# A graph network on one core: block tables fetched by GpSimd's indirect transfers, index copies made by VectorE

## The chip, the core and the metric

One core of a Trainium2 chip runs the whole program. Its engines are TensorE (PE; its weight loads are listed apart as PEld), VectorE (DVE), ScalarE (ACT), GpSimd (POOL) and SyncE (SP). SP, ACT and POOL also issue transfers, which the core's 16 DMA engines carry. The metric is the device time of one execution in microseconds, smaller is better. A row that names POOLq, SPq or ACTq speaks of that engine's instruction queue: register work, waits and the issue of transfers.

## What is computed

Two graph networks run one after the other over N = 6250 nodes and E = 200000 edges with feature width H = 48; edges come sorted by the network's "dst". Cut to what matters:

```python
# first network: src, dst are used as (src, dst); four attention layers
gate = silu(edge_attr @ F1W + F1b) @ F2W + F2b + (emb[z[src]] * (emb[z[dst]] @ adapt)).sum(-1)
h = LN(h + segment_sum(gate * h[dst] * cw * mj, src) / segment_sum(mj, src))
for i in range(4):
    Q, K = LN(h @ Wq[i]), LN(h @ Wk[i])
    score = (Q[src] * K[dst]).sum(-1) + 0.1 * (edge_attr * Q[src][:, :40]).sum(-1) + logm[dst]
    es = exp(min(score - segment_max(score, src)[src], 20))
    aggi = segment_sum(es / segment_sum(es, src)[src] * (h[dst] @ Wm[i]), src)
    h = LN(h + leaky(concat(h, aggi) @ Wu[i]))
x = x + h
# second network: one graph convolution
h = relu(LN(x)) @ W
x = x + segment_sum(h[src] * dinv[src] * dinv[dst], dst, with self loops) + b
```

## The kernel before

**Tiling.** Nodes lie in NB = 50 blocks of NP = 125. The kernel sorts the edges by block, first of the one end and then of the other, packs four edges of one block pair into a unit, and 128 units into a group; NG = 456 groups in each of the two orders. `blk_i[k]` holds the block number of each group in order k, `unit_of[k]` the row of each of its 128 units in the other order. To look up node rows, the kernel loads the block's table of 128 rows (in three bf16 parts, tile `own`) and the group's transposed one-hot matrix (`ohT`), and TensorE multiplies them: `gather_own`, 12 matrix products for a group.

**Passes.** Every pass is a loop over the 456 groups (`run_steps`: 8 groups, a hardware loop of 8 to a turn, the rest), with tiles in U = 8 slots: group i uses slot i mod 8. In order of time:
- the scatter: 391 steps, in each of which POOL issues four indirect transfers (L1062);
- the first fetch pass: POOL copies 128 row numbers into `idx[u]` (L1174), waits for its copy and fetches 128 records (L1177); SP reads the block number, loads the block's table from `far_d` (L1151) and stores rows (L1156);
- the gate pass in the other order, not changed;
- four layers. Each ends its dense part by writing the tables `far_d` and `own_d` to memory (semaphore `n_out`). Then comes the **destination pass**: SP loads `own` from `far_d` (L1614) and the edge attributes `ea_x` (L1615) for each group, ACT's queue loads `ohT` (L1892) for the group eight on. PE multiplies into one of four banks (L1102), DVE evicts 40 columns (L1711, counted by `x_half`), ACT the other 58 (L1902, counted by `x_rows`) and stores the group's rows to `xrow_d` (L1897). Then a pair loop over 228 pairs of groups, in which POOL fetches from `xrow_d` (L1670). The pair loop is not changed but for the semaphore that counts its index copies;
- the **message pass** of the second network: SP loads `ohT` (L2135) and `own` from `own_d` (L2136), PE multiplies (L2185), DVE and ACT each cast a half (L2148, L2159), ACT stores to `msg_d`;
- the **last pass**: POOL copies row numbers (L2246), waits, and fetches 128 messages (L2249); ACT copies four columns (L2261), DVE makes one-hot matrices (L1090) and adds the sum (L2222), PE sums (L2288), ACT stores.

**What sets the order.** Each engine's program is written out by hand, and an engine runs its own in order; engines meet only at semaphores. In SP's loop of the destination pass the load of group i waits for `x_half` of group i - 8. A block number is read from SBUF into a register of SP by `value_load` (L1108), ahead of the table's load, whose address it gives:

```python
b = block_of(sp, 1, i)
sp.dma_start(own[u][:, :], of_block(far_d, b, PARTS * KW)).then_inc(rec_in[u], 16)
sp.dma_start(ea_x[u], of_group(xea_d, i)).then_inc(rec_in[u], 16)
```

Of the kernel before, what the change touches and what calls it, by code (L numbers as in the profile page):

```python
# [6 lines left out]
I32 = mybir.dt.int32  # L7
# [4 lines left out]
ds = bass.ds  # L12
# [139 lines left out]
def build(nc, x, src, dst, ea, weight, z, mult, Wq, gq, bq, Wk, gk, bk, Wm, Wu, go, bo,  # L152
          F1W, F1b, F2W, F2b, gn, bn, emb, adapt, W1, b1, out):
    ctx = ExitStack()
    with ctx:
# [28 lines left out]
        blk_d = [dram(f"blk_d{k}", [NG]) for k in range(2)]  # L184
        rec_g = rec_d[0:NG * EG, :].rearrange("(g p j) c -> g p (j c)", p=P, j=J)
# [68 lines left out]
        fresh = sb("fresh", [P, NG])  # L254
# [115 lines left out]
        cos_in = sem("cos_in")  # L370
# [69 lines left out]
        with nc.Block() as block:  # L440
# [136 lines left out]
            def _(act):  # L577
# [13 lines left out]
                act.wait_ge(cos_in, 1)  # L591
# [5 lines left out]
            def _(v):  # L597
# [29 lines left out]
                v.tensor_scalar(cosw, cosw, 6.0, None, ALU.min).then_inc(cos_in, 1)  # L627
# [71 lines left out]
                v.tensor_scalar(fresh[:, :], keep[0][:, :], -1.0, 2.0 * BIG, ALU.add, ALU.mult)  # L699
# [443 lines left out]
        with nc.Block() as block:  # L1143
# [25 lines left out]
            def _(pool):  # L1169
                def body(i, u):  # L1170
# [3 lines left out]
                    pool.tensor_copy(idx[u][:, 0:1], unit_of[1][:, ds(i, 1)]).then_inc(x_unit, 1)  # L1174
# [8 lines left out]
            def _(v):  # L1183
# [371 lines left out]
        l_unit = sem("l_unit")  # L1555
        x_half = sem("x_half")
        x_done = sem("x_done")
        a_kept = sem("a_kept")
# [16 lines left out]
        with nc.Block() as block:  # L1575
            @block.sync
            def _(sp):
                with sp.Fori(0, LAYERS) as l:
# [30 lines left out]
                    def load_x(i, u):  # L1609
# [3 lines left out]
                        b = block_of(sp, 1, i)  # L1613
                        sp.dma_start(own[u][:, :], of_block(far_d, b, PARTS * KW)).then_inc(rec_in[u], 16)  # L1614
# [41 lines left out]
            def _(pool):  # L1656
                with pool.Fori(0, LAYERS) as l:
                    base = l * PAIRS
                    pool.wait_ge(x_done, l + 1)
                    pool.sem_inc(held, 1)  # L1660

                    def body(i, u):
# [3 lines left out]
                        pool.tensor_copy(idx[u][:, 0:G], unit_of[0][:, ds(i * G, G)]).then_inc(l_unit, 1)  # L1666
                        pool.wait_ge(l_unit, i + base + 1)
# [8 lines left out]
            def _(v):  # L1676
                v.memset(peaks[:, 0:1], -BIG)
                v.memset(own_out[:, :, H:QW], 1.0)
# [4 lines left out]
                with v.Fori(0, LAYERS) as l:  # L1683
# [22 lines left out]
                    def evict(i, u):  # L1706
                        v.wait_ge(x_far, XF + l * NG + i + 1)
                        if at_least(i, U):
# [4 lines left out]
                                               op0=ALU.mult, op1=ALU.add).then_inc(x_half, 1)  # L1713

                    v.wait_ge(n_out, l * STORES + STORES)
# [4 lines left out]
                    def products(i, u):  # L1720
                        v.wait_ge(row_in[u], GATED + after_pair(32, l, i))
# [154 lines left out]
            def _(act):  # L1876
                with act.Fori(0, LAYERS) as l:
# [13 lines left out]
                    def load_x(i, u):  # L1891
                        act.dma_start(ohT[u], of_group(xohT_d, i)).then_inc(rec_in[u], 16)  # L1892

# [5 lines left out]
                    def evict(i, u):  # L1899
# [4 lines left out]
                        if before(i + U, NG):  # L1904
# [412 lines left out]
```

## Time and profile before

| | us |
|---|---|
| median of 3 runs | 17343.56 (17339.04 to 17360.29) |
| the profiled execution | 17358.85 |
| its span, first to last instruction | 17357.1 |
| destination passes, four, from the first load to the end of the last eviction | 3816 |
| message pass, first to last eviction | 910 |
| last pass, first to last fetch | 915 |
| first fetch pass, first to last fetch | 968 |

Over the span PE is busy 9736.7 us (56%), DVE 9994.3 (58%), ACT 6749.0 (39%) and POOL 5196.5 (30%). No engine is full, so each pass must be read by itself: what ends the idle time there, and which queue never waits. SP issues most transfers and does no arithmetic, so it has no busy time in the page at all; its queue is seen only in the starts of the transfers that it issues and in its waits.

### The profile page before, as it was taken

The page shows a single profiled execution, that of the slowest core. Times are in us where ns is not written, and L with a number is a line of the kernel's source. Part 1 is how long each engine was busy: PE and PEld are TensorE (multiplying, and loading weights), DVE is VectorE, ACT ScalarE, POOL GpSimd, SP SyncE. Part 2 cuts the span into 40 slices and gives each one's busy share as a digit, 9 for nine tenths or more (in the row PEclk, how much of TensorE's full clock was granted, in tenths as well). Part 3 has the DMA queues.
Part 4 walks back from the last instruction along what each step waited for, and adds up shares of the span by engine and source line. Part 5 has one row for each costly group of instructions (what it writes and reads, how often), then busy time and mean ns, then how long its engine had stood idle before and what let it go on. Part 6 is the DMA issues. An engine that isn't in the chain of part 4 may idle for free. (4 is left out here: it accounts for less than half of the span.)

```text
span 17357.1 us, 511264 instructions
## 1 busy us (share of the span) xinstructions
PE 9736.7 (56%) x128847; PEld 8113.9 (47%) x128847; DVE 9994.3 (58%) x37024; ACT 6749.0 (39%) x18565; POOL 5196.5 (30%) x7101
## 2 busy tenths in 40 slices
PE   1488886667774555554555545555545555533332
PEld 1255555567774445553445544445544455531222
DVE  6766666667774138873158871168851188832344
ACT  0133333333331137761147741157731177722110
POOL 3377776533330013320023310023310033300154
PEclk7555555555555555555555555555555555555555
DMA  6344448986666876656876647776647766646534
GB/s 212 74 118 118 118 118 252 300 225 189 189 188 159 239 221 178 178 141 180 243 207 178 179 107 228 233 196 178 178 114 232 233 184 178 178 91 158 138 87 79
DMA packets 3657983, 3035.59 MB, mean 175 GB/s; under 512 B 1439811, under 2 KB 3442991, under 8 KB 3657507
## 3 DMA queue, kind: packets, MB, share of 16 engines
q1 hardware_dynamic: 2449069, 1415.81, 33.2%
q10 hardware_dynamic: 966544, 947.48, 16.9%
q0 software_dynamic: 242144, 669.65, 14.0%
q8 instruction: 98, 1.61, 0.0%
q14 instruction: 128, 1.05, 0.0%
HBM read 2047.98 MB, written 971.84 MB: 174 GB/s over the span
## 5 line engine op out<-in xcount | busy, mean ns | idle before, releaser
L1932 ACT ACTIVATE meta<-meta,score 128x128 f32<-128x128 bf16 x7296 | 2315.4, 388 | 249.6 <-DVE score L1730 249.6
L1666 POOL CAST idx<-unit_of 128x2 int32 (+1 forms) x912 | 170.0, 186 | 7009.3 <-SPq L1622 4663.1
L1062 POOL DMA_INDIRECT rec_d<-rec,idx x1564 | 1550.1, 991 | 716.1 <-issue 481.6
L1102 PE MATMUL p_t<-own,hots 125*128 125x98 bf16 x10944 | 1032.9, 279 | 1137.0 <-DMA rec<-xea_d 958.1
L1102 PEld LDWEIGHTS p_t<-own,hots 125*128 125x128 bf16 x10944 | 865.1, 138 | 1303.9 <-issue 1302.8
L2023 PE MATMUL p_mT<-ident,meta 128*128 128x128 f32 x1824 | 623.2, 445 | 1382.1 <-DVE meta L1740 1382.1
L1670 POOL DMA_INDIRECT tab<-xrow_d,idx x1216 | 1160.0, 954 | 701.1 <-POOL idx L1666 494.8
L1711 DVE SCALAR_TENSOR_TENSOR tab<-rec,p_t 128x160 f32<-128x160 f32 x912 | 293.8, 322 | 1784.2 <-PE p_t L1102 1784.2
L1102 PE MATMUL p_agg<-own,hots 125*128 125x98 bf16 (+1 forms) x8208 | 734.3, 273 | 611.1 <-DMA rec<-xea_d 318.6
L1448 PE MATMUL p_agg<-work,meta 128*128 128x49 f32 x3648 | 873.0, 414 | 354.7 <-DVE acc L1368 346.3
L1902 ACT ACTIVATE tab<-p_t 128x232 f32<-128x232 f32 x912 | 332.7, 365 | 1827.7 <-DVE tab L1711 1822.0
L1102 PE MATMUL p_mg<-own,hots 125*128 125x98 bf16 (+1 forms) x8208 | 735.0, 273 | 505.3 <-DMA rec<-xea_d 283.1
L1448 PEld LDWEIGHTS p_agg<-work,meta 128*128 128x128 f32 x3648 | 812.1, 328 | 391.2 <-issue 390.4
L2023 PEld LDWEIGHTS p_mT<-ident,meta 128*128 128x128 f32 x1824 | 263.1, 203 | 1499.4 <-issue 1478.1
L1102 PEld LDWEIGHTS p_agg<-own,hots 125*128 125x128 bf16 x8208 | 615.5, 137 | 741.2 <-issue 739.7
L1102 PEld LDWEIGHTS p_mg<-own,hots 125*128 125x128 bf16 x8208 | 616.7, 137 | 631.4 <-issue 628.9
L1090 DVE TENSOR_SCALAR hots<-row_iota,rec 128x128 bf16<-128x128 bf16 x3648 | 693.4, 263 | 373.4 <-DMA own<-ei_d 296.8
L1944 ACT ACTIVATE rec<-work 128x392 bf16<-128x392 f32 x912 | 483.4, 530 | 1074.6 <-DVE work L1784 1074.6
L2032 PE MATMUL p_mg<-parts,hots 125*128 125x1 bf16 x14592 | 486.4, 166 | 515.7 <-DVE parts L1775 514.0
L851 DVE SCALAR_TENSOR_TENSOR hots<-row_out,tab,below 128x128 bf16<-128x128 f32 (+3 forms) x1564 | 768.1, 547 | 0.0
L2032 PEld LDWEIGHTS p_mg<-parts,hots 125*128 125x128 bf16 x14592 | 436.6, 105 | 596.6 <-DVE parts L1775 594.6
L1670 POOL DMA_INDIRECT rec<-xrow_d,idx x608 | 580.0, 954 | 348.7 <-POOL idx L1666 247.3
(355 smaller groups left out, 26609.5 us busy)
## 6 DMA issues: line engine op xcount, KB each, us to landing
xrow_d<-tab ACTq DMA_DIRECT2D x1824, 196.0 KB
hots<-xohT_d ACTq DMA_DIRECT2D x1824, 128.0 KB
hots<-yohT_d SPq DMA_DIRECT2D x608, 256.0 KB
hots<-yoh_d SPq DMA_DIRECT2D x608, 256.0 KB
rec<-xea_d SPq DMA_DIRECT2D x1824, 80.0 KB
own<-far_d SPq DMA_DIRECT2D x1824, 73.5 KB
row_out<-keyT_d SPq DMA_DIRECT2D x391, 256.0 KB
rec<-rec_d SPq DMA_DIRECT2D x456, 182.0 KB
```

What stands on the lines that cost most here:

```text
L851: ins = v.scalar_tensor_tensor(out=equal(s, j)[0:w, :, 0:w], in0=keyT[u % KR][0:w, 0:j + 1, 0:w], scalar=keys[0:w, ds(i * J + j, 1)], in1= ...
L1062: pool.indirect_dma_start(out=rec_d[:, :], out_offset=bass.IndirectOffsetOnAxis(ap=idx[u][0:w, j:j + 1], axis=0), in_=rec_w[u][0:w, j, :], ...
L1090: ins = v.tensor_scalar(place[:, j, :], row_iota[:, :], tile[:, j, col:col + 1], None, ALU.is_equal)
L1102: mm = pe.matmul(bank[:, j * width:(j + 1) * width], hotT[0:NP, j * P:(j + 1) * P], table[0:NP, k * width:(k + 1) * width], start=(k == 0) ...
L1448: mm = pe.matmul(p_agg[:, 0:VW], ohf[u % S][:, j, :], gvals[u % 2][:, j, :], start=(j == 0), stop=(j == J - 1))
L1670: pool.indirect_dma_start(out=pair_f[u][:, g * J * KW:(g + 1) * J * KW], out_offset=None, in_=xrow_d[:, :], in_offset=bass.IndirectOffsetO ...
L1711: v.scalar_tensor_tensor(out=row[u][:, :, 0:RBF], in0=ea_x[u].rearrange("p (j c) -> p j c", j=J), scalar=0.1, in1=far_bank[u % 4][:, 0:J * ...
L1902: act.activation(row[u][:, :, RBF:KW], far_bank[u % 4][:, 0:J * KW].rearrange("p (j c) -> p j c", j=J)[:, :, RBF:KW], ACT.Copy).then_inc(x ...
L1932: act.activation(masked[s][:, j, :], neg[s][:, j, :], ACT.Identity, bias=score[u][:, j:j + 1]).then_inc(l_mask, 1)
L1944: act.activation(v3[s][:, 0], fvals[s], ACT.Copy).then_inc(l_vhi, 1)
L2023: mm = pe.transpose(p_mT[s][:, g * P:(g + 1) * P], tops[s][:, g, :], ident[:, :])
L2032: mm = pe.matmul(p_mg[:, j:j + 1], ohT2[u][0:NP, j * P:(j + 1) * P], parts[u % 2][:, j // J, k:k + 1], start=(k == 0), stop=(k == PARTS - 1))
```

## The change

- In the destination pass and the message pass the block's table is no longer loaded by SP from an address in a register. POOL fetches its 128 rows with an indirect transfer, from views `far_rows` and `own_rows` of the same tables; row p of group i is `128 * block + p`. These numbers are kept for all groups in `rows_x` and `rows_y`.
- DVE copies a group's column of row numbers into `idx[u][:, 2:3]` right after it evicts the group eight earlier, and counts it in `x_row`; POOL's only wait in these loops is for `x_row`. PE waits for the table by `row_in[u]`, next to `rec_in[u]`.
- The load of `ohT` in the destination pass moves from ACT's queue to SP's. SP reads no block number there any more.
- In the first fetch pass and in the last one, the copy of row numbers moves from POOL to DVE, eight groups ahead (`idx[u][:, 0:1]`, counted by `x_unit`).
- `fresh` takes the place of `keep[0]` (computed later), `cos_in` and `l_unit` are folded into other semaphores, and once, before the message pass, a row of block numbers is loaded and scaled into `rows_y`.

```diff
@@ first fetch pass and last pass: POOL, then DVE
-                    pool.tensor_copy(idx[u][:, 0:1], unit_of[1][:, ds(i, 1)]).then_inc(x_unit, 1)
                     pool.wait_ge(x_unit, i + 1)
...
+                    if before(i + U, NG):
+                        v.tensor_copy(idx[u][:, 0:1], unit_of[1][:, ds(i + U, 1)]).then_inc(x_unit, 1)
+                for u in range(U):
+                    v.tensor_copy(idx[u][:, 0:1], unit_of[1][:, u:u + 1]).then_inc(x_unit, 1)
@@ row numbers of the tables
+                v.tensor_scalar(rows_x[:, :], blk_row[:, 1:NG + 1], float(P), lane[:, 0:1], ALU.mult, ALU.add)
@@ destination pass, SP
-                        b = block_of(sp, 1, i)
-                        sp.dma_start(own[u][:, :], of_block(far_d, b, PARTS * KW)).then_inc(rec_in[u], 16)
+                        sp.dma_start(ohT[u], of_group(xohT_d, i)).then_inc(rec_in[u], 16)
                         sp.dma_start(ea_x[u], of_group(xea_d, i)).then_inc(rec_in[u], 16)
@@ destination pass, POOL
+                    pool.wait_ge(n_out, l * STORES + STORES)
+                    pool.sem_inc(held, 1)
+                    def tables(i, u):
+                        pool.wait_ge(x_row, l * NG + i + 1)
+                        pool.sem_inc(held, 1)
+                        pool.indirect_dma_start(
+                            out=own[u][:, :], out_offset=None, in_=far_rows,
+                            in_offset=bass.IndirectOffsetOnAxis(ap=idx[u][:, 2:3], axis=0)).then_inc(row_in[u], 16)
+                    run_steps(pool, tables, NG)
@@ destination pass, DVE, after the eviction of group i
+                        if before(i + U, NG):
+                            v.tensor_copy(idx[u][:, 2:3], rows_x[:, ds(i + U, 1)]).then_inc(x_row, 1)
@@ destination pass, ACT
-                        if before(i + U, NG):
-                            load_x(i + U, u)
@@ destination pass, PE
-                        pe.wait_ge(rec_in[u], LOADED[u] + after_step(48, l * NG + i, u))
+                        pe.wait_ge(rec_in[u], LOADED[u] + after_step(32, l * NG + i, u))
+                        pe.wait_ge(row_in[u], GATED + (X_IN + Y_IN[u]) * l + after_step(16, i, u))
@@ message pass, SP, then POOL
-                    b = block_of(sp, 0, i)
                     sp.dma_start(ohT[u], of_group(yohT_d, i)).then_inc(rec_in[u], 16)
-                    sp.dma_start(own[u][:, 0:PARTS * H], of_block(own_d, b, PARTS * H)).then_inc(rec_in[u], 16)
...
+                    pool.wait_ge(x_row, LAYERS * NG + i + 1)
+                    pool.sem_inc(held, 1)
+                    pool.indirect_dma_start(
+                        out=own[u][:, 0:PARTS * QW], out_offset=None, in_=own_rows,
+                        in_offset=bass.IndirectOffsetOnAxis(ap=idx[u][:, 2:3], axis=0)).then_inc(row_in[u], 16)
```

**SP in the destination pass**, one group in the loop before. L1108 is the reading of the block number, `own0` the table's tile, `rec` holds the attributes (`ea_x`), L1611 the wait of the next turn:

```order
L1108 ISA [waits x_half]
L1108 TENSOR_LOAD blk_i1
L1108 ISA x2
L1614 ISA
L1614 DMA own0<-far_d 128x294
L1615 ISA
L1615 DMA rec<-xea_d 128x160
L1611 ISA
```

The same group in the changed kernel (`hots` holds the one-hot matrices, `ohT` among them):

```order
L1621 ISA [waits x_half]
L1621 DMA hots<-xohT_d 128x512
L1622 ISA
L1622 DMA rec<-xea_d 128x160
L1619 ISA
```

Still two transfers for a group, but the register load and its checks are gone, and the wide `ohT` stands where the table's load stood.

**POOL in the last pass**, one group in the loop before:

```order
L2244 REGISTER_ALU [waits g_agg]
L2246 ISA [waits d_idx]
L2246 COPY idx0<-unit_of1 128x1
L2247 REGISTER_ALU
L2249 DMA tab<-msg_d,idx0 128x584 [waits x_unit]
```

And one group in the changed kernel, without buffer numbers (L2281 is register work of the next group):

```order
L2282 REGISTER_ALU [waits g_agg]
L2284 REGISTER_ALU [waits d_idx]
L2286 DMA tab<-msg_d,idx 128x584 [waits x_unit]
L2281 REGISTER_ALU
```

The copy no longer stands between the waits and the fetch; `x_unit` is now counted up by DVE, eight groups earlier.

**DVE in the destination pass** of the changed kernel, two of the first eight groups. L1729 is the eviction that was L1711:

```order
L1729 SCALAR_TENSOR_TENSOR tab<-rec,p_agg 128x4x40 [waits x_far]
L1733 COPY idx2<-rows_x 128x1
L1725 REGISTER_ALU
L1729 SCALAR_TENSOR_TENSOR tab<-rec,p_mg 128x4x40 [waits x_far]
L1733 COPY idx3<-rows_x 128x1
```

Before, the evictions followed one another with only the register work between them; now each has a copy of one column behind it.

## Rows read from the trace of the kernel before

**Rows 1.** Busy time by stage, the four destination passes; columns in the first line.

```profile
core 0: us, PE busy (x) PEld busy (x) DVE busy (x) ACT busy (x) POOL busy (x), PEclk, DMA share, GB/s
5438.00:6377.00 939.00, 515.84 (x5472) 433.25 (x5472) 146.90 (x456) 166.35 (x456) 0.19 (x1) 0.50 0.82 238
7930.00:8880.00 950.00, 515.04 (x5472) 433.30 (x5472) 146.92 (x456) 166.32 (x456) 2.29 (x4) 0.51 0.81 235
10429.00:11392.00 963.00, 514.75 (x5472) 432.75 (x5472) 146.93 (x456) 166.33 (x456) 0.52 (x2) 0.51 0.79 232
12944.00:13908.00 964.00, 514.59 (x5472) 432.93 (x5472) 146.93 (x456) 166.34 (x456) 0.18 (x1) 0.51 0.78 231
```

**Rows 2.** Destination pass: what PE and ACT waited for; busy, mean | idle before, releaser.

```profile
L1102 PE MATMUL p_t<-own,hots 125*128 125x98 bf16 x2040 | 193.3, 280 | 182.0 <-DMA rec<-xea_d 139.3 <-ACT tab L1902 42.0 <-issue 0.3
...
L1902 ACT ACTIVATE tab<-p_t 128x232 f32<-128x232 f32 x170 | 62.0, 365 | 311.5 <-DVE tab L1711 311.5
```

**Rows 3.** SP's queue, whole span: who waited for whom, us, times, longest.

```profile
SPq L1155 <- DVE tab L1200: 42.3, 21, 6.9
```

**Rows 4.** First pass up to 5638.3: evictions done, table loads issued (xcount).

```profile
L1711 DVE SCALAR_TENSOR_TENSOR tab<-rec,p_t x50: 321/322/323, 5445.1 to 5638.0; 128x160 f32<-128x160 f32 x50
L1711 DVE SCALAR_TENSOR_TENSOR tab<-rec,p_agg x24: 321/322/324, 5448.5 to 5632.5; 128x160 f32<-128x160 f32 x24
L1711 DVE SCALAR_TENSOR_TENSOR tab<-rec,p_mg x24: 321/322/323, 5449.5 to 5634.0; 128x160 f32<-128x160 f32 x24
...
L1614 SPq MOVE own<-far_d x101: 29/29/42, 5439.9 to 5638.3; - x101
```

**Rows 5.** Timeline of SP's queue in the destination pass: start, us, what.

```profile
6047.66 0.34 SPq L1614 DMA_DIRECT2D own<-far_d  x1
6048.19 0.34 SPq L1615 DMA_DIRECT2D rec<-xea_d  x1
6049.59 0.33 SPq L1614 DMA_DIRECT2D own<-far_d  x1
```

**Rows 6.** Line 1108 (block numbers), destination pass: ns min/median/max, first and last start.

```profile
L1108 SPq TENSOR_LOAD <-blk_i x341: 262/271/877, 5599.9 to 6298.1; - x171
```

**Rows 7.** DMA queues, 5600 to 6300: packets, MB, share of 16 engines.

```profile
q1 hardware_dynamic: 98200, 53.64, 31.6%
```

**Rows 8.** DMA queues, 2700 to 3600 (first fetch pass).

```profile
q0 software_dynamic: 27393, 79.79, 33.9%
```

**Rows 9.** Timeline of POOL in the scatter.

```profile
1506.44 1.05 POOL L1062 DMA_INDIRECT rec_d<-rec,idx  x1 [0.30 <-issue]
1507.79 0.96 POOL L1062 DMA_INDIRECT rec_d<-rec,idx  x1 [0.30 <-issue]
```

**Rows 10.** Timeline of POOL in the last pass.

```profile
16800.24 0.20 POOL L2246 CAST idx<-unit_of 128x1 int32 x1
16801.26 0.96 POOL L2249 DMA_INDIRECT tab<-msg_d,idx  x1 [0.81 <-POOL idx L2246]
```

**Rows 11.** Fetches and loads of three passes: ns min/median/max, first to last start.

```profile
L1177 POOL DMA_INDIRECT rec<-rec_d,idx x456: 962/962/1171, 2689.9 to 3657.7; - x152
...
L2136 SPq DMA_DIRECT2D own<-own_d x456: 332/333/378, 15453.6 to 16361.1; - x152
...
L2249 POOL DMA_INDIRECT tab<-msg_d,idx x456: 962/962/1032, 16371.4 to 17286.2; - x152
```

**Rows 12.** Busy time by stage: last pass, message pass, first fetch pass.

```profile
16450.00:17200.00 750.00, 238.00 (x4476) 199.10 (x4476) 342.64 (x1866) 77.67 (x374) 438.05 (x748) 0.50 0.36 87
15500.00:16300.00 800.00, 254.39 (x1596) 149.29 (x1596) 218.68 (x799) 163.88 (x399) 0.00 (x0) 0.50 0.63 158
2700.00:3600.00 900.00, 573.08 (x6788) 481.34 (x6788) 560.89 (x2561) 292.56 (x850) 510.21 (x858) 0.54 0.99 296
```

**Rows 13.** A small DVE copy of the message pass, and the landing of an earlier gather (L518).

```profile
L2145 DVE COPY tab<-drow 128x8 bf16 x399 | 65.4, 164 | 6.9
...
DMA to landing us min/median/max: 2.7/2.9/68.1
```

More of the change, by code:

```diff
@@ L253, in build @@
         keep = [sb(f"keep{k}", [P, NG]) for k in range(2)]
-        fresh = sb("fresh", [P, NG])
+        rows_x = sb("rows_x", [P, NG], I32)
+        fresh = keep[0]
+        rows_y = peaks[:, 0:NG].bitcast(I32)
         unit_of = [sb(f"unit_of{k}", [P, NG]) for k in range(2)]
@@ L1553, in dense_act @@
                     then[1]()
-        l_unit = sem("l_unit")
         x_half = sem("x_half")
         x_done = sem("x_done")
+        x_row = sem("x_row")
+        X_IN = before_step(16, NG, 0)
+        Y_IN = [32 * (PAIRS // R) if u < R else 0 for u in range(U)]
         a_kept = sem("a_kept")
@@ L1713, in evict @@
                                                op0=ALU.mult, op1=ALU.add).then_inc(x_half, 1)
+                        if before(i + U, NG):
+                            v.tensor_copy(idx[u][:, 2:3], rows_x[:, ds(i + U, 1)]).then_inc(x_row, 1)
+                    for u in range(U):
+                        v.tensor_copy(idx[u][:, 2:3], rows_x[:, u:u + 1]).then_inc(x_row, 1)
                     v.wait_ge(n_out, l * STORES + STORES)
@@ L1909, in _ @@
                     act.sem_inc(held, 1)
-                    for u in range(U):
-                        load_x(u, u)
                     run_steps(act, evict, NG)
@@ L2087, in _ @@
                 v.drain().then_inc(c_tab, 1)
+                v.wait_ge(blk_in, 48)
+                v.tensor_scalar(rows_y, peaks[:, 0:NG], float(P), lane[:, 0:1], ALU.mult, ALU.add)
+                v.drain()
             @block.scalar
@@ L2124, in msg_half @@
                     msg_bank[u % 2][q][:, 0:2 * PARTS * H].rearrange("p (j c) -> p j c", j=2))
-        M_IN = [LOADED[u] + before_step(48, LAYERS * NG, 0) for u in range(U)]
+        M_IN = [LOADED[u] + before_step(32, LAYERS * NG, 0) for u in range(U)]
+        M_ROWS = [GATED + LAYERS * (X_IN + Y_IN[u]) for u in range(U)]
         with nc.Block() as block:
@@ L2148, in body @@
                     v.tensor_copy(to, made).then_inc(g_vals, 1)
+                    if before(i + U, NG):
+                        v.tensor_copy(idx[u][:, 2:3], rows_y[:, ds(i + U, 1)]).then_inc(x_row, 1)
+                for u in range(U):
+                    v.tensor_copy(idx[u][:, 2:3], rows_y[:, u:u + 1]).then_inc(x_row, 1)
                 run_steps(v, body, NG)
@@ L2224, in body @@
                                            op0=ALU.mult, op1=ALU.add).then_inc(g_acc, 1)
+                    if before(i + U, NG):
+                        v.tensor_copy(idx[u][:, 0:1], unit_of[1][:, ds(i + U, 1)]).then_inc(x_unit, 1)
+                for u in range(U):
+                    v.tensor_copy(idx[u][:, 0:1], unit_of[1][:, u:u + 1]).then_inc(x_unit, 1)
                 hots(0, 0)
```

28 lines of the change are left out of this document (16 added, 12 removed).

## The prediction

> **What bounds the kernel now.** I began with the busy shares. No engine passes 58%, so the time lies in waits, and the first view to read is busy time by stage. In the four destination passes [rows 1] nothing is full: PE 516 of 939 us, DVE 147, ACT 166, the 16 DMA engines 0.82 falling to 0.78. The passes take 939 + 950 + 963 + 964 = 3816 us, or 2.09 us for each of 1824 groups. Next, who waits for whom: PE ends most of its idle time on `rec<-xea_d`, the last transfer that SP issues for a group, and ACT only follows DVE [rows 2]. That looks like a transfer bound, but a load can be late because it was slow or because it was issued late. The view of SP's queue decides. In all three loops from which the change takes something (destination, message, first fetch) SP's list of waits holds one entry, 42.3 us on L1155 [rows 3]; L1612, the wait for a free slot, is not in it. The counts say the same: at 5638.3 the load of group 100 (the 101st) starts, which needs 93 evictions, and 98 have started [rows 4]. SP is five groups late and never waits, so **SP's queue sets the pace**: 1.93 us from one table load to the next [rows 5], plus a loop jump every eighth group.
>
> The message pass has the same form: SP issues its loads from 15453.6 to 16361.1, 1.99 us a group [rows 11], with DMA at 0.63 and PE at 32% [rows 12]. In the last pass POOL is the chain: copy 0.20 us, a wait of 0.81, fetch 0.96 [rows 10], 2.01 us a group [rows 11], with DVE at 343 of 750 us and DMA at 0.36 [rows 12]. The first fetch pass has the same POOL chain at 2.13 us [rows 11], but its DMA share is 0.99 [rows 12].
>
> **The change part by part.** *Destination pass, the queues.* SP loses the register load, 0.27 us [rows 6], and its checks, and still issues two transfers of 0.34. So it needs at most 1.93 - 0.27 = 1.66 us; the table load's place, from the end of the attributes' issue at 6048.53 to 6049.59, shrinks by the checks too [rows 5], and I take 1.3 to 1.4. ACT loses an issue and was not the bound. POOL issues one indirect transfer a group: the nearest rows are the scatter's, 1.35 us apart over a wait and 0.96 long with a gap of 0.30, so 1.26, where it runs on [rows 9]. I take 1.36. PE needs 12 products in about 1.14 (0.095 each, 193.3 / 2040) and was idle 45% of the time [rows 1, 2]. DVE adds a copy, priced by a DVE copy of 8 columns at 164 ns [rows 13], to a load of 0.32 a group: free, and it stands eight groups ahead of its reader.
>
> *Destination pass, the transfers.* What is late next is the DMA engines. Share by time over the four passes is 939 x 0.82 + 950 x 0.81 + 963 x 0.79 + 964 x 0.78 = 3052 us, 1.67 us a group [rows 1]. The table moves to POOL's queue. The queue that carried it took 31.6% of 700 us for 53.64 MB, 66 us of one engine for a MB [rows 7]; POOL's queue took 33.9% of 900 us for 79.79 MB, 61 [rows 8]. For 75 KB that is 0.31 against 0.29 us over 16 engines, a gain of 0.02: 1.65. The highest share in the trace is 0.99 [rows 12], so 1.67 us a group. This exceeds POOL's 1.36 and SP's 1.4, so the DMA engines are the new bound: 1824 x 1.67 = 3046, **770 us less**. The bounds of this term: if part of the share is waiting for memory that a fuller queue hides, down to 1.50 between POOL's floor and this one (1080 less); if bursts and landings keep the share at 0.90, 1.65 / 0.90 = 1.83 (478 less).
>
> The Trainium skill ("DMA: Bandwidth & Descriptors", section "Issuing engines are not separate DMA queues") says that issuing from several engines saves only the sequencer's issue time, which is usually small next to the transfer. By that rule taking the table from SP's queue would be worth nearly nothing; rows 3 and 4 speak against it here, but it is a rival below.
>
> *Message pass.* SP keeps one transfer and no register load, under 1.1 us. POOL needs 1.36 a group. DMA is 0.63 x 1.99 = 1.26 us a group as it stands; the narrower table rows (294 B) on POOL's queue may add 0.1. ACT and DVE are below 30% [rows 12]. I take 1.40: 456 x (1.99 - 1.40) = **269 less**. Bounds 1.36 (287) and 1.60 (178).
>
> *Last pass.* The copy (0.20) and the wait behind it (0.81) go; a gap of 0.30 takes their place, as in the scatter. From 0.96 + 0.30 = 1.26 without and 1.35 with a wait [rows 9], 1.38 with some pauses. DVE had 343 us for 374 groups, 0.92 each, and gets 0.16: 1.08. DMA had 0.36 x 2.01 = 0.72. POOL stays the bound: 456 x (2.01 - 1.38) = **287 less**. Bounds 1.33 (310) and 1.50 (233), the second if DVE's copy, queued behind its sum and its waits, makes POOL wait.
>
> *First fetch pass.* POOL's 2.0 us chain goes, but the DMA share is 0.99 already, SP keeps its register load and two issues, and DVE (561 us for 429 groups, 1.31 each) gets 0.16 more [rows 12]. I take 0.03 us a group, **15 less**; bounds 0 and 60. *Once:* `rows_x`, `rows_y` and a row of block numbers, under 5 us, partly beside other work; four fills of the loops as before. Taken as +3.
>
> **The sum.** The profiled execution: 17358.85 - 770 - 269 - 287 - 15 + 3 = 16020.9. It stood 15.3 us above the median of the three runs (17343.56), so I forecast **16005 us**.
>
> **The rivals.** *A, the DMA engines give out earlier.* For: the share was already 0.8, and its parts come in bursts. Against: 0.99 was held over 900 us [rows 12]. Destination 478 less, message 178, last 233, first 0: 17343.6 - 889 + 3 = 16458.
>
> *B, POOL's issue is the bound everywhere.* For: a share can hide waiting for memory. Against: the pass moves 238 GB/s at 0.82 and would need more than the 296 GB/s that the first fetch pass holds at 0.99 [rows 1, 12]. Destination at 1.40 (1824 x 0.69 = 1262 less), message 287, last 310, first 60: 15428.
>
> *C, the transfers were the bound after all* (the page's rule): PE waits for a transfer by name [rows 2]. Then only the last and first fetch passes gain, 287 + 15: 17045. Against: rows 3 and 4.
>
> *D, slower: the ring of eight goes round too slowly.* A gather starts only after DVE's copy for its slot, which stands behind the eviction of the group eight earlier. The round is copy 0.16, POOL 1.0, landing, products 1.14, eviction 0.32. With the landing of an earlier gather, 2.9 us [rows 13], it is 5.5 us, 0.7 a group. It decides once a gather needs over 8 x 2.09 - 2.6 = 14 us to land behind the packets of the other queues. At 17 us the destination pass takes 2.45 a group, 1824 x 0.36 = 657 more, and the message pass the same 0.36, 164 more; less 287 + 15 this is 17343.6 + 522 = 17865. Against: the first fetch pass has such gathers in a ring of eight at a DMA share of 0.99 and holds 2.13 us.
>
> *E, the change does not do what it says:* DVE's copies arrive late, so POOL waits on them and the queues merely change places; within 35 us of 17343.56.
>
> **How the numbers follow.** The forecast 0.60, A 0.19, B 0.12, C 0.04, D 0.03, E 0.02. The range takes in A's 16458 and on the other side the low bounds together, 1080 + 287 + 310 + 60 = 1737 less, 15610: from 15600 to 16470. It leaves out C, D, E and most of B, and the far sides of A. About 0.2%, 35 us, is what a measurement of this kernel can tell from no change: faster 0.95 (forecast, A, B, C), same 0.02, slower 0.03.
>
> **What would show it.** In the changed profile: the four destination passes near 760 us each with a DMA share above 0.95; SP's list now has a long entry for `x_half` at L1619; PE's idle time ends on a transfer. In the last and the message pass POOL's fetches are 1.26 to 1.40 us apart, with 0.30 before each, not 0.81. POOL's busy time grows by about 2280 x 0.96 = 2190 us and loses the copies. Wrong if SP still waits nowhere, if the destination share stays near 0.8 (A) while POOL waits at L1670, or if POOL's fetches there come less than 1.45 us apart (B).

## The result, and the profile after

The changed kernel takes **15316.36 us** (median of 4 runs, 15311.91 to 15322.10), against 17345.96 before (4 runs, 17339.04 to 17360.29): a ratio of 0.8829, 95% interval 0.8814 to 0.8844. The forecast was 16005 and the range 15600 to 16470, so the kernel is faster than the range's low end, and faster than rival B's 15428 too. The profiled execution took 15311.91 us, its span is 15310.1.

The four destination passes, busy time by stage (columns as in [rows 1]):

```profile
5431.00:6036.00 605.00, 409.54 (x5472) 354.99 (x5472) 174.96 (x904) 165.91 (x456) 429.53 (x454) 0.73 1.07 367
7591.00:8197.00 606.00, 415.72 (x5472) 358.92 (x5472) 174.96 (x904) 165.94 (x456) 429.76 (x454) 0.72 1.07 367
9752.00:10359.00 607.00, 414.55 (x5472) 357.04 (x5472) 174.97 (x904) 165.91 (x456) 429.67 (x455) 0.72 1.07 366
11914.00:12522.00 608.00, 413.10 (x5472) 360.20 (x5472) 175.00 (x904) 165.88 (x456) 429.70 (x455) 0.72 1.07 366
```

Their sum is 2426 us against 3816 in [rows 1]: 1390 less, where the forecast was 770. The bytes are the same, but they move at 367 GB/s instead of 238. The last column but one is unusual: **the DMA share is 1.07**. It is the summed time of all packets over 16 engines, and packets overlap: at times more than 16 are under way at once, so it can exceed 1.

The last, the message and the first fetch pass (for [rows 12]):

```profile
14700.00:15200.00 500.00, 247.47 (x4655) 207.01 (x4651) 375.97 (x2328) 80.51 (x387) 369.06 (x390) 0.50 0.65 135
14100.00:14600.00 500.00, 251.07 (x1603) 150.87 (x1604) 251.66 (x1198) 163.67 (x399) 378.06 (x401) 0.50 0.93 255
2700.00:3600.00 900.00, 557.09 (x6784) 476.53 (x6784) 573.23 (x2975) 291.52 (x848) 403.97 (x426) 0.57 0.98 296
```

| | before, us | after, us | less | forecast |
|---|---|---|---|---|
| destination passes, four | 3816 | 2426 | 1390 | 770 |
| message pass, first to last eviction | 910 | 568 | 342 | 269 |
| last pass, first to last fetch | 915 | 599 | 316 | 287 |
| first fetch pass, first to last fetch | 968 | 964 | 4 | 15 |
| span | 17357.1 | 15310.1 | 2047 | |

The four rows add up to 2052, so nothing else moved by more than a few us. In what follows the pace of a pass is the time from its first to its last eviction over 455. By it the destination passes went from 2.04, 2.06, 2.09 and 2.10 us a group to 1.324, 1.325, 1.326 and 1.328.

The queues, in the timelines. SP in the destination pass (for [rows 5]), then POOL there, in the message pass and in the last pass (for [rows 9] and [rows 10]); columns start, us, what, and in square brackets the idle time before:

```profile
5699.70 0.33 SPq L1621 DMA_DIRECT2D hots<-xohT_d  x1
5700.21 0.36 SPq L1622 DMA_DIRECT2D rec<-xea_d  x1
5700.96 0.33 SPq L1621 DMA_DIRECT2D hots<-xohT_d  x1
...
5702.22 0.33 SPq L1621 DMA_DIRECT2D hots<-xohT_d  x1
```

```profile
5700.32 0.95 POOL L1672 DMA_INDIRECT own<-far_d,idx  x1 [0.30 <-issue]
5701.57 0.94 POOL L1672 DMA_INDIRECT own<-far_d,idx  x1 [0.30 <-DVE idx L1733]
...
14300.58 0.95 POOL L2163 DMA_INDIRECT own<-own_d,idx  x1 [0.30 <-issue]
14301.83 0.94 POOL L2163 DMA_INDIRECT own<-own_d,idx  x1 [0.30 <-issue]
...
14900.73 0.95 POOL L2286 DMA_INDIRECT tab<-msg_d,idx  x1 [0.31 <-issue]
14901.99 0.94 POOL L2286 DMA_INDIRECT tab<-msg_d,idx  x1 [0.30 <-issue]
```

SP now comes round in 1.26 us instead of 1.93. POOL's fetches are **1.25 us apart** in all three passes, 0.95 and a gap of 0.30. Only in the message pass do they run on like this throughout (1.249 from first to last); in the last pass pauses bring the mean to 1.317. SP's waits over the whole span (for [rows 3]), of the destination, the message and the first fetch pass:

```profile
SPq L2154 <- DVE tab L2177: 241.6, 312, 3.1
...
SPq L1158 <- DVE tab L1202: 28.5, 15, 4.7
SPq L1620 <- DVE tab L1729: 26.8, 82, 1.1
```

In the message pass SP now waits in 312 of 456 groups: it is no longer the bound there. In the destination passes it waits 82 times in 1824, 26.8 us in all, so its queue is still nearly always late. And the DMA queues from 5500 to 6000 (for [rows 7]: queue, packets, MB, share; the first line is for all):

```profile
DMA packets 181957, 185.36 MB, mean 371 GB/s; under 512 B 24236, under 2 KB 175922, under 8 KB 181957
...
q1 hardware_dynamic: 109311, 80.89, 49.7%
q10 hardware_dynamic: 54545, 76.05, 41.0%
q0 software_dynamic: 18101, 28.41, 17.1%
```

The three shares add up to 1.08. So three candidates lie within 6% of one another in this pass, SP's queue at 1.26, POOL's at 1.25 and the DMA engines at a share over 1, and these rows alone do not say which of them sets 1.326.

### The profile page after: what moved, and what is told of

Same layout as the page of the kernel before. It is cut to its first block and busy times, and to the rows that moved or that the text cites. A ratio compares the mean times of both kernels' runs of the same rounds, so it can differ in the third digit from the quotient of the medians.

```text
span 15310.1 us, 509287 instructions
## 1 busy us (share of the span) xinstructions
PE 9308.6 (61%) x128847; PEld 7810.6 (51%) x128847; DVE 10187.6 (67%) x40218; ACT 6745.8 (44%) x18565; POOL 7147.0 (47%) x8469
## 5 line engine op out<-in xcount | busy, mean ns | idle before, releaser
L1672 POOL DMA_INDIRECT own<-far_d,idx x1824 | 1726.3, 946 | 1517.2 <-DMA own_d<-rec 847.9
L1105 PE MATMUL p_t<-own,hots 125*128 125x98 bf16 x10944 | 840.0, 247 | 563.8 <-DMA rec<-xea_d 221.7
L1105 PEld LDWEIGHTS p_t<-own,hots 125*128 125x128 bf16 x10944 | 718.6, 120 | 674.3 <-issue 668.4
L1729 DVE SCALAR_TENSOR_TENSOR tab<-rec,p_t 128x160 f32<-128x160 f32 x912 | 293.9, 322 | 946.6 <-PE p_t L1105 849.4
L1105 PE MATMUL p_agg<-own,hots 125*128 125x98 bf16 (+1 forms) x8208 | 645.6, 251 | 386.5 <-DMA own<-far_d 163.0
L1105 PE MATMUL p_mg<-own,hots 125*128 125x98 bf16 (+1 forms) x8208 | 642.6, 250 | 362.3 <-DMA own<-far_d 169.3
L1105 PEld LDWEIGHTS p_agg<-own,hots 125*128 125x128 bf16 x8208 | 543.3, 125 | 486.3 <-issue 483.4
L1105 PEld LDWEIGHTS p_mg<-own,hots 125*128 125x128 bf16 x8208 | 542.3, 125 | 458.2 <-issue 453.8
```

What stands on the lines that cost most here:

```text
L1105: mm = pe.matmul(bank[:, j * width:(j + 1) * width], hotT[0:NP, j * P:(j + 1) * P], table[0:NP, k * width:(k + 1) * width], start=(k == 0) ...
L1672: pool.indirect_dma_start(out=own[u][:, :], out_offset=None, in_=far_rows, in_offset=bass.IndirectOffsetOnAxis(ap=idx[u][:, 2:3], axis=0)) ...
```

## The experiments

### What SP's register load was worth

The kernel before, without the register load: SP loads block 0's table from a fixed address in the destination and message passes. The same bytes move on the same queues, but every group multiplies block 0's rows. Label `const_block`.

```diff
-                        b = block_of(sp, 1, i)
-                        sp.dma_start(own[u][:, :], of_block(far_d, b, PARTS * KW)).then_inc(rec_in[u], 16)
+                        sp.dma_start(own[u][:, :], far_d[0, :, :]).then_inc(rec_in[u], 16)
...
-                    b = block_of(sp, 0, i)
-                    sp.dma_start(own[u][:, 0:PARTS * H], of_block(own_d, b, PARTS * H)).then_inc(rec_in[u], 16)
+                    sp.dma_start(own[u][:, 0:PARTS * H], own_d[0, :, 0:PARTS * H]).then_inc(rec_in[u], 16)
```

> The kernel before, in which SP loads the table of block 0 for every group of the destination passes and the message pass, from a fixed address: the register load of the block number is gone, the two transfers of SP, their sizes and queues stay, nothing is given to GpSimd. The output is wrong (it leaves out the choice of the block). Theory 1 (SP's instruction queue was the only bound, and a DMA share by time below 1 says little of the work): SP needs 1.93 - 0.6 = 1.3 us a group, the destination passes fall from 2.07 to 1.33 to 1.40 us a group at over 340 GB/s, the message pass from 2.00 to 1.2 to 1.3; in all near 15700 us. Theory 2 (the step of the prediction: the share is work, 1.67 us a group with these packets, and only GpSimd's larger packets made the changed kernel faster than that): destination 1.65 to 1.70 us a group, in all near 16300 us. Theory 3 (the table's transfer on SP's queue is itself the cost): no change, 17340 us.

Measured: 15896.77 us (2 runs, 15885.67 to 15907.87), ratio 0.9157, interval 0.9131 to 0.9184. The destination passes ran at 1.470, 1.478, 1.476 and 1.477 us a group, the message pass at 1.212. Busy time by stage, 500 us of the first destination pass:

```profile
5500.00:6000.00 500.00, 384.43 (x4055) 321.48 (x4053) 108.56 (x338) 122.66 (x338) 0.00 (x0) 0.50 1.03 330
```

SP's list of waits from 5450 to 6000:

```profile
SPq L1612 <- DVE tab L1710: 125.4, 315, 0.7
```

With the same transfers and no POOL work, the engines moved 330 GB/s where they had moved 238. That disposes of "the transfers were the bound", and of the forecast's 1.67 as well: not a byte less moved, and the pass was 0.20 faster than 1.67. The run missed its first theory too (1.33 to 1.40 a group, near 15700 us), by 197 us: SP now waits in most groups, so another queue came up at 1.47. It is ACT's, in its timeline:

```profile
5700.86 0.34 ACTq L1891 DMA_DIRECT2D hots<-xohT_d  x1
5701.51 0.37 ACTq L1896 DMA_DIRECT2D xrow_d<-tab  x1
5702.13 0.36 ACT L1901 ACTIVATE tab<-p_agg 128x232 f32<-128x232 f32 x1 [1.06 <-DVE tab L1710]
5702.28 0.34 ACTq L1891 DMA_DIRECT2D hots<-xohT_d  x1
```

From one load of `ohT` to the next are 1.42 us (5702.28 - 5700.86), for an activation, two issues and their waits. Over the pass the median is 1.43, and 1.77 over the jump of the hardware loop; seven and one make 1.475, the pace of the pass. The row of the activation names DVE as what ended the idle time, but DVE had long evicted its columns of that group: in the first pass of this run ACT's eviction starts 3.6 us after DVE's has ended (median of 456 groups), where before the change, and in the changed kernel, it starts 0.1 us after. ACT came late because its own queue was issuing, and PE waits for its evictions, a median of 0.29 us in each group there.

### The two halves of the change

`copies_only` is the kernel before with only the index copies on DVE; `tables_only` is the changed kernel with those copies on POOL again. Both compute the whole. The edit of the last pass, as in `copies_only` (the first fetch pass has the same):

```diff
-                    pool.tensor_copy(idx[u][:, 0:1], unit_of[1][:, ds(i, 1)]).then_inc(x_unit, 1)
...
+                    if before(i + U, NG):
+                        v.tensor_copy(idx[u][:, 0:1], unit_of[1][:, ds(i + U, 1)]).then_inc(x_unit, 1)
```

> The kernel before with the index copies of the first fetch pass and the last pass made by VectorE eight groups ahead, and nothing else. If the parts add up as the two profiles read: last pass 1.33 us a group in place of 2.01, first fetch pass about 4 us shorter, in all 17346 - 314 - 4 = 17030 us. If the last pass gained only because the message pass ahead of it got shorter or from anything else, the total stays within 50 us of 17346.

Measured: 17053.01 us, ratio 0.9823 (0.9795 to 0.9852). Its last pass runs at 1.314 us a fetch, its first fetch pass takes 969 us, its destination passes 2.07 to 2.09 a group.

> The changed kernel with the index copies of the first fetch pass and the last pass given back to GpSimd: the tables' indirect transfers alone. If the parts are independent: 15316 + 318 = 15634 us, destination 1.33 and message 1.25 us a group as in the changed kernel, last pass 2.01. If the copies matter to the table loops too, it is slower than that.

Measured: 15626.48 us, ratio 0.9001 (0.8975 to 0.9028). Destination 1.32 to 1.33 a group, message 1.249, last pass 2.01. The two halves save 306 and 1733 us of the same session's 17359.04, 2039 together, and the whole change 2030 (17345.96 - 15316.36): they add up, and the copies are worth the last pass alone.

### Which queue sets 1.326: transfers taken away

Three kernels move less in the destination pass and compute something else there. `half_oh` leaves out half of the columns of each one-hot matrix, `half_gathers2` the table of every second group (POOL then issues half as many fetches, and DVE copies half as many columns), `half_both` both.

```diff
-                        sp.dma_start(ohT[u], of_group(xohT_d, i)).then_inc(rec_in[u], 16)
+                        sp.dma_start(ohT[u][:, 0:EG // 2], xohT_d[ds(i, 1), :, 0:EG // 2].rearrange("a p c -> p (a c)")).then_inc(rec_in[u], 16)
@@ tables of the destination pass
+                        if u % 2:
+                            return
```

> The changed kernel, in which GpSimd gathers the table for every second group of the destination passes only (the odd groups multiply a stale table, so the output is wrong); 38 KB of 489 KB a group less. Theory POOL (1.25 us from fetch to fetch plus its pauses set the 1.326 us a group): POOL then needs 0.63 a group, the pass falls to SP's pace, 1.25 to 1.28. Theory DMA (16 engines full at 369 GB/s): 451 KB at 369 GB/s is 1.22, so again 1.25 to 1.28. Theory SP: no change, 1.32. In all about 100 us less than 15316 in the first two, 0 in the third; half_oh tells the first two apart.

> The changed kernel, in which SP loads only the first half of each group's one-hot matrix in the destination passes (512 of 1024 B a row, the rest is stale, so the output is wrong). The number of transfers on every queue stays, 66 KB of 489 KB a group go. Theory DMA (engines full): the pass falls from 1.326 to the issue floor, 1.26 to 1.28 us a group, about 100 us in all. Theory POOL or SP (issue-bound): no change, 1.31 to 1.33, under 30 us in all.

> Both of these together: every second gather and half of each one-hot matrix. 385 KB a group, 1.05 us at 369 GB/s, POOL 0.63. What is left is SP's issue of two transfers and its wait (0.33 + 0.36 and register work, 1.26 from load to load in the changed kernel's timeline). Theory SP-next: 1.25 to 1.28 us a group, no better than the better one of the two single runs. If SP's 1.26 is itself a wait for the engines behind it, the pass falls below 1.2.

| | us (2 runs each) | ratio, interval | us a group, four passes |
|---|---|---|---|
| `half_gathers2` | 15284.88 | 0.8802 (0.8777 to 0.8828) | 1.299, 1.303, 1.298, 1.296 |
| `half_oh` | 15255.46 | 0.8785 (0.8760 to 0.8811) | 1.291, 1.296, 1.290, 1.289 |
| `half_both` | 15268.09 | 0.8793 (0.8767 to 0.8818) | 1.283, 1.290, 1.280, 1.281 |

Busy time by stage of `half_both`, 500 us of the first destination pass:

```profile
5500.00:6000.00 500.00, 340.86 (x4664) 301.55 (x4662) 137.01 (x582) 141.22 (x387) 181.81 (x193) 0.75 0.97 300
```

SP's timeline in the same kernel:

```profile
5700.93 0.33 SPq L1621 DMA_DIRECT2D hots<-xohT_d  x1
...
5702.16 0.33 SPq L1621 DMA_DIRECT2D hots<-xohT_d  x1
...
5703.65 0.33 SPq L1621 DMA_DIRECT2D hots<-xohT_d  x1
```

The two single runs came out between their theories: `half_gathers2` at 1.30 where 1.25 to 1.28 or 1.32 was expected, `half_oh` at 1.29 where 1.26 to 1.28 or 1.31 to 1.33 was. By total time the gains are hardly clear of noise: the interval of the changed kernel begins at 0.8814, and those of the three runs end at 0.8828, 0.8811 and 0.8818. By the pace, all four passes of each run agree. With 300 GB/s in place of 371, and POOL idle more than half of the time, the pass gained only 0.04 of 1.326. SP's loads are 1.23 to 1.25 apart and 1.49 over the jump of the hardware loop; seven and one of them make 1.27. This points at SP's queue as a floor of 1.28 just under the pass, but it does not show it: PE, the evictions and the ring of eight slots are the same in all three.

### The one-hot load back on ACT's queue

The changed kernel, with `ohT` of the destination pass loaded by ACT again; it computes the whole. Label `oh_on_act`.

```diff
-                        sp.dma_start(ohT[u], of_group(xohT_d, i)).then_inc(rec_in[u], 16)
@@ ACT, after its eviction
+                        if before(i + U, NG):
+                            load_x(i + U, u)
```

> The changed kernel with the load of the one-hot matrix back on ScalarE's queue, as before; SP issues only the attributes. The run with a fixed block had this split and came to 1.475 us a group. If ScalarE's queue bounded that run (0.36 us of eviction, two issues of 0.34 and 0.36, waits and register work, 1.41 us from wait to wait in the trace of before), this one comes to 1.42 to 1.50 us a group, 200 us slower than 15316, and the move of this load to SP was a needed part of the change. If the 16 engines or the table's packets on SP's queue bounded it, this one stays at 1.32.

Measured: 15590.04 us, ratio 0.8978 (0.8952 to 0.9004); destination 1.456, 1.467, 1.470, 1.466. POOL fetches the tables as in the changed kernel, SP has one issue left, and the pass is as slow as in `const_block`: SP waits 242.9 us and 322 times from 5450 to 6000, where in the changed kernel it waits 4.7. Busy time by stage, then SP's list of waits:

```profile
5500.00:6000.00 500.00, 389.16 (x4104) 325.68 (x4104) 131.54 (x684) 124.15 (x342) 322.82 (x342) 0.50 1.03 334
```

The list, `oh_on_act`:

```profile
SPq L1620 <- DVE tab L1728: 242.9, 322, 2.4
```

ACT's queue repeats as in `const_block`: 1.41 us from load to load, 1.76 over the loop jump, seven and one together 1.455 a group, and its evictions start 3.5 us after DVE's. So two kernels that load the table in different ways, and share ACT's two issues, stop at 1.46 to 1.48. They also share PE's low clock, 0.50, but PE is busy only 389 of 500 us there and waits for ACT. Moving the one-hot load was no tidying: by the pace it is worth 1824 x (1.465 - 1.326) = 254 us of the 2030, by the times of two sessions 15590.04 - 15316.36 = 274.

### A quarter of a queue moved

Two edits of the changed kernel that compute the whole. `mixed`: in the message pass SP loads the table of every fourth group, POOL fetches three. `split_oh`: in the destination pass ACT's queue loads the one-hot matrix of every fourth group, SP three. `split_mixed` has both.

```diff
@@ mixed: message pass, SP; POOL and DVE's copies leave these groups out
+                    if u % 4 == 3:
+                        b = block_of(sp, 0, i)
+                        sp.dma_start(own[u][:, 0:PARTS * H], of_block(own_d, b, PARTS * H)).then_inc(rec_in[u], 16)
@@ split_oh: destination pass, SP, then ACT
-                        sp.dma_start(ohT[u], of_group(xohT_d, i)).then_inc(rec_in[u], 16)
+                        if u % 4 < 3:
+                            sp.dma_start(ohT[u], of_group(xohT_d, i)).then_inc(rec_in[u], 16)
...
+                        if u % 4 == 3 and before(i + U, NG):
+                            load_x(i + U, u)
```

> The changed kernel, with the table of every fourth group of the message pass loaded by SP again, from an address in a register; POOL fetches the other three. Theory (POOL's 1.25 us from fetch to fetch is the bound of that pass): POOL needs 0.75 x 1.25 = 0.94 us a group, SP one issue and a quarter of a register load with its issue, 0.5 + 0.25 x 1.1 = 0.8, so the pass falls from 1.249 to 1.0 to 1.1 us a group, set by the DMA engines or ACT's queue: 15316 - 456 x 0.2 = 15225 (15200 to 15250). Rival (the DMA engines, share 0.93 in that pass, or PE set it): 1.20 or more, 15295 or above. Destination passes unchanged at 1.326.

Measured: 15266.93 us (5 runs, 15256.70 to 15270.74), ratio 0.8794 (0.8782 to 0.8806). The message pass fell from 1.249 to 1.110 us a group, well past the rival's 1.20 and just short of the theory's 1.0 to 1.1, and the time is 17 us above its range. Where it stops is in the window, here of `mixed`; the changed kernel has 0.93 and 255 GB/s in this pass:

```profile
14100.00:14500.00 400.00, 220.75 (x1432) 135.90 (x1432) 220.63 (x989) 147.22 (x359) 253.98 (x270) 0.50 1.07 285
```

POOL's 1.25 us was the bound. What stops the pass at 1.11 was not tested. The share of 1.07 points at the DMA engines. It is not SP's queue, which waits there (26.1 us of the 400), nor POOL's, whose fetches have pauses between them, and ACT waits mostly for PE.

> The changed kernel, with the one-hot matrix of every fourth group of the destination pass issued by ACT's queue again, the other three by SP; the same bytes move. Theory (SP's two issues, 1.28 us with its loop jump, are the floor and the full DMA engines add 0.04): SP falls to about 1.15, POOL's 1.25 is next, so the pass comes to 1.27 to 1.31 us a group, 15316 - 1824 x 0.03 = 15260 (15230 to 15300). Rival (the DMA engines at 369 GB/s set 1.326 by themselves): nothing moves, 1.32 to 1.33, 15305 to 15325. A second rival (ACT's queue, which was the bound when it issued all of them at 1.46, is late in its slots and the ring follows it): slower, 1.35 or more, 15360 and above.

Measured: 15314.02 us (5 runs, 15311.22 to 15324.68), ratio 0.8825 (0.8813 to 0.8838): no change from the changed kernel. Destination 1.323, 1.323, 1.323, 1.322. **The theory missed here**: SP was relieved and the pass did not move. Busy time by stage of `split_oh`, in the first destination pass:

```profile
5500.00:6000.00 500.00, 338.12 (x4533) 295.92 (x4532) 145.18 (x754) 137.64 (x378) 355.95 (x377) 0.72 1.07 370
```

The same stretch of the changed kernel:

```profile
5500.00:6000.00 500.00, 339.80 (x4548) 295.26 (x4548) 145.45 (x756) 137.88 (x379) 356.46 (x377) 0.73 1.08 371
```

SP's waits from 5450 to 6000, first in `split_oh`, then in the changed kernel:

```profile
SPq L1620 <- DVE tab L1730: 61.2, 103, 1.5
...
SPq L1620 <- DVE tab L1729: 4.7, 16, 0.5
```

SP now waits, and the share and the rate are what they were. So 1.326 is not SP's number. That it is the DMA engines' can be counted in the traces, from the start and the length of every packet: how much of the time 16 packets or more are under way.

| 500 us of the first destination pass | share | GB/s | time with 16 or more packets | mean packet of 1024 bytes |
|---|---|---|---|---|
| before (700 us from 5600) | 0.82 | 238 | 28% | 59 ns |
| `const_block` | 1.03 | 330 | 77% | 51 ns |
| `oh_on_act` | 1.03 | 334 | 78% | 50 ns |
| `half_both` | 0.97 | 300 | 57% | |
| the changed kernel | 1.08 | 371 | 97% | 47 ns |
| `split_oh` | 1.07 | 370 | 96% | 47 ns |

In the changed kernel and in `split_oh` the engines have hardly a pause left; in the kernels that another queue bounds they have. SP's queue is a second limit just behind. In the message pass of `mixed` the same count gives 86%, so there the case for the engines is weaker.

> Both edits together: every fourth one-hot matrix of the destination pass by ACT's queue, every fourth table of the message pass by SP. They lie in different passes, so the gains should add: theory 15316 - 91 - 55 = 15170 (15130 to 15230), faster than both kernels. If neither bound was read rightly: 15300 or above.

Measured: 15260.74 us (5 runs, 15258.17 to 15269.82), ratio 0.8793 (0.8781 to 0.8805). That is above its expected range (15130 to 15230): it has the gain of `mixed` and nothing from the other edit. `mixed` and `split_mixed` are faster than both kernels: their intervals end at 0.8806 and 0.8805, that of the changed kernel begins at 0.8814, and the medians are 49 and 56 us lower. They ran in another session than the changed kernel, each against its own runs of before; `split_oh`, in their session, came within 3 us of the changed kernel.

### Two limits at once

If the DMA engines hold at 1.32 and SP at 1.28, then neither `half_both` nor `split_oh` alone can show much, and both together must. The edit of `split_oh` was put into `half_oh` and into `half_both`; what these leave out is left out here too.

> half_oh (half of the one-hot matrix's columns is not transferred in the destination pass, so half of the lookup multiplies stale columns) with the matrix of every fourth group issued by ACT's queue. half_oh gave 1.291 us a group at a DMA share of 1.03 and 328 GB/s. Theory of two limits close together (369 to 371 GB/s for the DMA engines at 1.32, SP's queue at 1.28, POOL at 1.25): SP's limit is moved too, POOL's is left, so 1.25 to 1.27 a group, 15255 - 1824 x 0.03 = 15200 (15180 to 15230). Rival (SP's queue is no limit, the rest comes from memory and bursts): 1.285 to 1.295, within 15 of 15255.

Measured: 15188.53 us (4 runs, 15185.90 to 15190.30), ratio 0.8755 (0.8740 to 0.8769). Destination 1.253, 1.257, 1.255, 1.256. That is POOL's number, and its timeline shows fetch after fetch without a pause:

```profile
5699.10 0.94 POOL L1673 DMA_INDIRECT own<-far_d,idx  x1 [0.30 <-issue]
5700.35 0.95 POOL L1673 DMA_INDIRECT own<-far_d,idx  x1 [0.30 <-issue]
5701.60 0.94 POOL L1673 DMA_INDIRECT own<-far_d,idx  x1 [0.30 <-issue]
```

ACT's queue issues every fourth one-hot matrix here as in `split_oh`, so these issues are not what held `split_oh` at 1.323.

> half_both (half of the matrix's columns and every second table not transferred in the destination pass) with the matrix of every fourth group issued by ACT's queue. half_both gave 1.283 us a group at 300 GB/s, with POOL idle most of the time. Theory: there SP's queue alone sets the pace, SP falls to about 1.15, the DMA engines need 1.283 x 300 / 370 = 1.04, POOL 0.63, so 1.13 to 1.20 a group, 15268 - 1824 x 0.11 = 15065 (15010 to 15130), and the destination pass follows SP's queue as before the change. Rival (something that all of these kernels share sets 1.28, PE, the eviction or the round of eight slots): 1.27 or more, 15250 and above.

Measured: 15041.03 us (4 runs, 15034.03 to 15044.24), ratio 0.8669 (0.8654 to 0.8683). Destination 1.159, 1.157, 1.165, 1.157, with fewer issues on SP's queue and the same bytes as `half_both`:

```profile
5500.00:6000.00 500.00, 315.35 (x5019) 279.00 (x5018) 157.62 (x648) 164.63 (x446) 201.87 (x221) 0.84 1.01 323
```

The evictions, the ring and PE's program are unchanged and now go at 1.16, so they did not set 1.28: SP's queue did. Only PE's clock differs (0.84 against 0.75), and at 0.75 PE was busy 0.88 of 1.283 us a group. No run has a ring of another depth, so the share that the landing times in a ring of eight have in any of these numbers stays open. The limits of the destination pass, one above the other:

| limit | us a group | shown by |
|---|---|---|
| SP's queue with the register load | 2.04 to 2.10 | before; gone in `const_block` |
| ACT's queue with two issues | 1.46 to 1.48 | `const_block`, `oh_on_act` |
| DMA engines, 367 to 371 GB/s, share 1.07 to 1.08 | 1.32 to 1.33 | the changed kernel, `split_oh` |
| SP's queue, two issues | 1.28 | `half_both` against `split_half_both` |
| POOL, one fetch | 1.25 | `split_half_oh` |
| what is left with 3/4 of SP's loads, half the tables and half the columns | 1.16 | `split_half_both` |

## Why the prediction was wrong, and where it was right

- **What bounds the kernel: right.** SP's queue set the pace in the destination and message passes, POOL's chain in the last. `const_block` takes only register work from SP and gains 1462 us (its session's 17359.04 - 15896.77), where rival C (the transfers were the bound) leaves it nothing. The Trainium skill's rule behind C ("DMA: Bandwidth & Descriptors", section "Issuing engines are not separate DMA queues") has two halves. That all queues share the same 16 engines is seen here, once the queues are fast enough: 1.323 with the loads spread over three queues, as with two. That the issue is usually small next to the transfer is not so here: 2.09 us against 1.33 with equal bytes.
- **The failed step** is this one: "Share by time over the four passes is ... 3052 us, 1.67 us a group", and from it "so 1.67 us a group ... the DMA engines are the new bound". The DMA engines did become the bound, but at 1.326, not 1.67. The step took the busy share for an amount of work that stays with the bytes. It does not: share times pace is 0.82 x 2.04 = 1.67 before, 1.03 x 1.47 = 1.51 in `const_block` with the same bytes on the same queues, and 1.07 x 1.326 = 1.42 after. Most of the difference is in the length of packets of the same size: those of 1024 bytes took 59 ns on average before, 51 in `const_block` and 47 after, those of 588 bytes 42, 35 and 33. So a packet's time held waiting, and under the heavier load it held less; what they waited for no run shows. A smaller part is that POOL's transfer carries the table mostly in packets of 4116 bytes, which is seven rows. The step also took 0.99 for a ceiling, because it was the highest in the trace; 1.07 was reached in two passes. 1824 x (1.67 - 1.326) = 627 us of the miss of 689 are this one term.
- **Its low bound was cut short too.** The text allowed waiting in the share "down to 1.50", an end halfway to POOL's floor, and rival B was weighed down by the rate of the first fetch pass, 296 GB/s. That was the rate of a pass that needs no more, not what the engines can carry: they carry 371.
- **Its signs.** SP's list was to get a long entry for `x_half`; it has 26.8 us in 82 of 1824 groups, as SP's queue stood so near to the bound. Fetches of POOL less than 1.45 us apart in the destination pass were to mean rival B; they are 1.25 apart, and B is still not what sets 1.326 there.
- **Rival B** (POOL's issue everywhere) had the time nearest to the result, 15428, but not its mechanism in the destination pass, where it sets in only at 1.25 (`split_half_oh`). It is right in the message and last passes.
- **POOL's price**, 1.36 to 1.40 us, was 0.11 to 0.15 too high. The scatter's 1.26, without a wait, was the row to take: a wait that has been fulfilled adds nothing, and the fetches stand 1.25 apart with a wait ahead of each. That is 456 x (1.40 - 1.249) = 69 us in the message pass and 29 in the last.
- **SP's price**, 1.3 to 1.4, was 1.26 plus the jump, 1.28. **ACT's queue** was passed over with "loses an issue and was not the bound". True, but it stood at 1.46, the next limit behind SP's; had the change left the one-hot load there, the pass would have ended at 1.46.
- **First fetch pass:** 15 forecast, 4 measured, within its bounds; `copies_only` has 969 us, too. POOL's chain was not the bound there. What is, was not tested. The share of 0.98 is no proof any more: only 65% of the time are 16 or more packets under way there. SP's queue waits 5.7 us in the 900 of that pass, and PE waits there for SP's table load; that speaks for SP, whose register load the change leaves in this loop.
- **DVE's copies** (0.16 forecast) take 0.15 us and cost nothing that shows. The ring of eight did not go round too slowly: D would have been 17865.
- **POOL's busy time** rose from 5196.5 to 7147.0, 1951 us; 2280 fetches of 0.946 less 912 copies of some 0.20 make 1975.

## What to carry to other kernels

Write down, for each queue that issues transfers, the time from one round of a loop to the next, and sort them: the change is worth the distance from the first to the second, and so on down the list; a queue that "was not the bound" has its place in it. A DMA busy share measured under a light load is no amount of work, and the highest rate seen in a trace is a lower bound of what the engines can do. Two limits a few per cent apart hide each other: relieving either alone shows almost nothing, so test them together before you cross one off.

## What the runs showed of the hardware

- The DMA share reached 1.08 at 371 GB/s in the destination pass and 1.07 at 285 GB/s in the message pass of `mixed`, with smaller rows. Neither is a sure mark of full engines: `oh_on_act` has a share of 1.03 with ACT's queue as its bound. The count of packets under way tells more, 97% of the time at 16 or more in the changed kernel and 78% in `oh_on_act`; its highest value is 25, which is how the share comes to stand above 1.
- PE's granted clock rose. It was 0.50 to 0.51 (the 1.2 GHz level) in the passes before, and 0.50 in `const_block` and `oh_on_act`, where PE was busy 384 to 389 of 500 us; it is 0.72 to 0.73 in the changed kernel, a mixture of the two levels, and 0.84 in `split_half_both`. A product took 94 ns before (515.84 / 5472) and takes 75 now (409.54 / 5472). PE's busy time was under the pace of the pass throughout (0.90 of 1.326 us), so it was no limit by its busy time, but what the faster products give to the rest of the chain was not tested.
- On SP's queue an issue with its wait or its register work takes 0.51 to 0.75 us from start to start (5699.70, 5700.21, 5700.96), of which the row shows 0.33. The register load and its checks took 0.67 more (1.93 - 1.26), though the load's own row has 0.27 [rows 6].
- An indirect fetch of 128 rows takes POOL 1.25 us (0.95 busy and a gap of 0.30), the same whether the rows are 588 bytes wide (destination) or narrower (message pass), and whether the DMA engines are full or at a share of 0.65.
